# Last feed-forward of a two-layer decoder: VectorE's steps interleaved, and the wide product of three groups computed from split operands

### What does this kernel compute?

```python
logits = jnp.einsum('bsd,ed->bse', x, Wg) + bg
scores = jax.nn.softmax(logits, axis=-1)
topv, topi = jax.lax.top_k(scores, TOP_K)            # TOP_K = 2 of E = 4
w = jnp.sum(jax.nn.one_hot(topi, E, dtype=x.dtype) * topv[..., None], axis=-2)
base = jnp.einsum('bsd,fd->bsf', x, Wi)              # d = 256, f = 1024
lora_low = jnp.einsum('bsd,erd->bser', x, A)
lora = jnp.einsum('bser,efr->bsef', lora_low, B)
h = jax.nn.relu(base[:, :, None, :] + lora)
expert_out = jnp.einsum('bsef,df->bsed', h, Wo)
out = jnp.einsum('bse,bsed->bsd', w, expert_out)
```

### What does the change do?

From the second group on, the wide product is computed from rounded operands: `wi` and the group's transposed inputs `x1T` are each rounded by ScalarE (`_hi`), GpSimd takes the rest (`_lo`), and TensorE multiplies hi with hi, lo with hi and hi with lo, six matmuls in place of two. The weights are split once, during the first group, behind the inputs of the second group in GpSimd's order. On VectorE the three operations that make `h` are taken apart: the sum of step n, the last operation of step n-1, the scaling of step n and the split of step n-2 follow each other. The projection moves from n-2 to n-3, `h_hi` and `h_lo` get four buffers, and side work moves between steps. SBUF of earlier stages is freed ahead of the last one, and the semaphores of one earlier stage are cleared. Uncut parts of the diff:

```diff
         h = ph.sb("h", [128, 2, GT])
-        h_hi, h_lo = ph.sb("h_hi", [128, 3, GT], F32R), ph.sb("h_lo", [128, 3, GT], F32R)
+        h_hi, h_lo = ph.sb("h_hi", [128, 4, GT], F32R), ph.sb("h_lo", [128, 4, GT], F32R)
         wo_hi, wo_lo = ph.sb("wo_hi", [128, FC, D], F32R), ph.sb("wo_lo", [128, FC, D], F32R)
         yT = ph.sb("yT", [128, KC, GT])
 
         result = ph.sb("result", [S, 2, GB, D])
+        wi_hi, wi_lo = ph.sb("wi_hi", [128, KC, F], F32R), ph.sb("wi_lo", [128, KC, F], F32R)
+        x1T_hi, x1T_lo = ph.sb("x1T_hi", [128, 2, KC, GT], F32R), ph.sb("x1T_lo", [128, 2, KC, GT], F32R)
...
+            def split_inputs(g):
+                for c in range(KC):
+                    pool.wait_ge(x1T_hi_ready, KC * (g - 1) + c + 1)
+                    nc.gpsimd.tensor_tensor(x1T_lo[:, g % 2, c], x1T[:, c, g * GT:(g + 1) * GT],
+                                            x1T_hi[:, g % 2, c].bitcast(F32), ALU.subtract).then_inc(x1T_lo_ready, 1)
+
+            split_inputs(1)
+            for n in range(4):
+                c, part = n % 2, slice(n // 2 * 512, n // 2 * 512 + 512)
+                pool.wait_ge(wi_hi_ready, n + 1)
+                nc.gpsimd.tensor_tensor(wi_lo[:, c, part], wi[:, c, part], wi_hi[:, c, part].bitcast(F32), ALU.subtract
+                                        ).then_inc(wi_lo_ready, 1)
+
             for n, g in enumerate((G - 2, G - 1)):
                 group = slice(g * GB, (g + 1) * GB)
                 pool.wait_ge(hot_ready, n + 1)
                 nc.gpsimd.tensor_tensor(one_hot[:, 1, group], one_hot[:, 1, group], one_hot[:, 0, group], ALU.subtract
                                         ).then_inc(one_hot_step, 1)
+                split_inputs(g)
...
-            def activate(n):
-                g, f = divmod(n, FC)
+            def add_change(n):
                 dve.wait_ge(first_ready, n + 1)
                 dve.wait_ge(change_done, n + 1)
-                if f == 0:
-                    dve.wait_ge(rows_ready, g + 1)
-                nc.vector.tensor_tensor(z_second[:, f % 2, :], z_first[:, f % 4, :], change_ps[:, 0, 0:GT], ALU.add
-                                        ).then_inc(h_step, 1)
-                dve.wait_ge(h_step, n * 3 + 1)
-                nc.vector.scalar_tensor_tensor(z_second[:, f % 2, :], z_second[:, f % 2, :], 0.0, ratio_rows[:, g % 2],
-                                               ALU.max, ALU.mult).then_inc(h_step, 1)
-                dve.wait_ge(h_step, n * 3 + 2)
-                nc.vector.scalar_tensor_tensor(h[:, f % 2, :], z_first[:, f % 4, :], 0.0, z_second[:, f % 2, :], ALU.max, ALU.add
-                                               ).then_inc(h_step, 1)
+                since(dve, h_ready, n - 1)
+                nc.vector.tensor_tensor(z_second[:, n % 2, :], z_first[:, n % 4, :], change_ps[:, 0, 0:GT], ALU.add
+                                        ).then_inc(sum_ready, 1)
+
+            def scale_second(n):
+                dve.wait_ge(sum_ready, n + 1)
+                if n % FC == 0:
+                    dve.wait_ge(rows_ready, n // FC + 1)
+                nc.vector.scalar_tensor_tensor(z_second[:, n % 2, :], z_second[:, n % 2, :], 0.0, ratio_rows[:, n // FC % 2],
+                                               ALU.max, ALU.mult).then_inc(scaled_ready, 1)
+
+            def add_first(n):
+                dve.wait_ge(scaled_ready, n + 1)
+                since(dve, h_lo_ready, n - 1)
+                nc.vector.scalar_tensor_tensor(h[:, n % 2, :], z_first[:, n % 4, :], 0.0, z_second[:, n % 2, :], ALU.max, ALU.add
+                                               ).then_inc(h_ready, 1)
 
             def split_h(n):
                 dve.wait_ge(h_hi_ready, n + 1)
-                nc.vector.tensor_tensor(h_lo[:, n % 3, :], h[:, n % 2, :], h_hi[:, n % 3, :].bitcast(F32), ALU.subtract
+                nc.vector.tensor_tensor(h_lo[:, n % 4, :], h[:, n % 2, :], h_hi[:, n % 4, :].bitcast(F32), ALU.subtract
                                         ).then_inc(h_lo_ready, 1)
 
...
-                activate(n)
+                add_change(n)
                 if n >= 1:
-                    split_h(n - 1)
+                    add_first(n - 1)
+                scale_second(n)
+                if n >= 2:
+                    split_h(n - 2)
                 if n == 1:
                     take_gate()
-                if g >= 1 and f in (2, 3):
-                    take_result(g - 1, 2 * f - 4)
-                    take_result(g - 1, 2 * f - 3)
+                if g >= 1 and f in (3, 5):
+                    take_result(g - 1, f - 3)
+                    take_result(g - 1, f - 2)
                 if f == 2 and 1 <= g <= 2:
                     take_shares(g, SHARES[g])
-                if f == 3 and g + 1 < G:
+                if f == (2 if g else 3) and g + 1 < G:
                     mask_low(g + 1)
                 if f == 4 and g + 1 < G:
                     split_low(g + 1)
-                if f == 5 and g < 2:
+                if f == 6 and g < 2:
                     find_best(g, G - 2 + g)
+            add_first(STEPS - 1)
+            split_h(STEPS - 2)
...
             def take_first(g, f):
                 n = g * FC + f
                 act.wait_ge(first_done, n + 1)
-                since(act, h_step, n * 3 - 9)
+                since(act, h_ready, n - 3)
                 nc.scalar.activation(z_first[:, f % 4, :], z_ps[:, f % 2, 0:GT], ACT.Copy).then_inc(first_ready, 1)
 
...
             def round_h(n):
-                act.wait_ge(h_step, 3 * n + 3)
-                if n >= 3:
-                    last_g, last_f = divmod(n - 3, FC)
+                act.wait_ge(h_ready, n + 1)
+                if n >= 4:
+                    last_g, last_f = divmod(n - 4, FC)
                     if last_f < FC - 1:
                         act.wait_ge(h_used, last_g * (FC - 1) + last_f + 1)
                     else:
                         act.wait_ge(yT_done, last_g * KC + KC)
-                nc.scalar.activation(h_hi[:, n % 3, :], h[:, n % 2, :], ACT.Copy).then_inc(h_hi_ready, 1)
+                nc.scalar.activation(h_hi[:, n % 4, :], h[:, n % 2, :], ACT.Copy).then_inc(h_hi_ready, 1)
...
+            def round_wide(n):
+                c, part = n % 2, slice(n // 2 * 512, n // 2 * 512 + 512)
+                nc.scalar.activation(wi_hi[:, c, part], wi[:, c, part], ACT.Copy).then_inc(wi_hi_ready, 1)
+
+            def round_inputs(g):
+                if g == 3:
+                    act.wait_ge(first_done, 2 * FC)
+                for c in range(KC):
+                    nc.scalar.activation(x1T_hi[:, g % 2, c], x1T[:, c, g * GT:(g + 1) * GT], ACT.Copy).then_inc(x1T_hi_ready, 1)
...
-                if g >= 1 and f == 1:
+                if g >= 1 and f == 2:
                     take_yT(g - 1)
                 round_h(n)
                 if f == 0 and 1 <= g <= 2:
                     weigh_shares(g)
+                if f == 1 and g + 1 < G:
+                    round_inputs(g + 1)
+                if g == 0 and 2 <= f < 4:
+                    round_wide(2 * f - 4)
+                    round_wide(2 * f - 3)
...
             def multiply_wide(g, f):
-                since(pe, first_ready, g * FC + f - 1)
+                at = slice(f * 128, (f + 1) * 128)
+                n = g * FC + f
+                since(pe, first_ready, n - 1)
+                if g == 0:
+                    for c in range(KC):
+                        nc.tensor.matmul(z_ps[:, f % 2, 0:GT], wi[:, c, at], x1T[:, c, 0:GT], start=(c == 0), stop=False)
+                    return
+                if g == 1 and f % 4 == 0:
+                    pe.wait_ge(wi_lo_ready, 2 + f // 2)
+                if f == 0:
+                    pe.wait_ge(x1T_lo_ready, KC * g)
                 for c in range(KC):
-                    nc.tensor.matmul(z_ps[:, f % 2, 0:GT], wi[:, c, f * 128:(f + 1) * 128],
-                                     x1T[:, c, g * GT:(g + 1) * GT], start=(c == 0), stop=False)
+                    hi, lo = x1T_hi[:, g % 2, c], x1T_lo[:, g % 2, c]
+                    nc.tensor.matmul(z_ps[:, f % 2, 0:GT], wi_hi[:, c, at], hi, start=(c == 0), stop=False)
+                    nc.tensor.matmul(z_ps[:, f % 2, 0:GT], wi_lo[:, c, at], hi, start=False, stop=False)
+                    nc.tensor.matmul(z_ps[:, f % 2, 0:GT], wi_hi[:, c, at], lo, start=False, stop=False)
...
             def multiply_change(g, f):
                 n = g * FC + f
-                since(pe, h_step, n * 3 - 2)
+                since(pe, sum_ready, n)
...
-                if g >= 1 and f in (2, 3):
-                    transpose_back(g - 1, f - 2)
-                if n >= 2:
-                    project_out(n - 2)
-                if f == 2 and g + 1 < G:
+                if g >= 1 and f in (3, 5):
+                    transpose_back(g - 1, f // 5)
+                if n >= 3:
+                    project_out(n - 3)
+                if f == (1 if g else 2) and g + 1 < G:
```

(28 more changed lines are left out.)

### Where does the old version spend its time?

One profiled execution on the slowest core, in us unless ns is written; L12 is line 12 of the kernel. 1 busy time (PEld: TensorE's weight loads), 2 busy tenths in 40 slices (PEclk: granted clock), 3 DMA queues, 4 the chain that ended last, 5 costly groups with the idle time before them and its releaser, 6 DMA issues. The chain is left out here.

```text
span 1659.3 us, 32375 instructions
## 1 busy us (share of the span) xinstructions
PE 1588.3 (96%) x11462; PEld 1318.4 (79%) x11462; DVE 1098.3 (66%) x2530; ACT 789.5 (48%) x2229; POOL 540.4 (33%) x589
## 2 busy tenths in 40 slices
PE   7999899999999999999999998999999899988997
PEld 6877677888888888888888877999988777655775
DVE  5466577666776766777766664455665488847796
ACT  2355345445454454545545441365512577753532
POOL 1022233433433333343343342445350134345100
PEclk9999999999999999999999998999999999998998
DMA  3000120000000000000002002577420000020000
GB/s 106 26 35 1 57 76 12 11 10 10 10 0 10 10 10 10 10 10 0 10 10 68 1 1 90 176 238 233 160 59 22 26 1 1 2 62 1 1 23 23
DMA packets 48807, 67.44 MB, mean 41 GB/s; under 512 B 11826, under 2 KB 42770, under 8 KB 46034
## 3 DMA queue, kind: packets, MB, share of 16 engines
q1 hardware_dynamic: 47186, 62.66, 11.8%
q0 software_dynamic: 1536, 3.67, 0.7%
HBM read 57.02 MB, written 9.31 MB: 40 GB/s over the span
## 5 line engine op out<-in xcount | busy, mean ns | idle before, releaser
L736 POOL TENSOR_TENSOR l0x_p_even<-l0x_p_even,l0x_inv 112x488 f32<-112x488 f32 x128 | 124.2, 1002 | 318.2 <-DVE l0x_inv L848 318.2
L980 ACT ACTIVATE l0x_p_even<-l0x_p_even,l0x_low 112x488 f32<-112x488 f32 x128 | 88.5, 694 | 146.6 <-DVE l0x_low L838 146.6
L825 DVE TENSOR_TENSOR l0x_kT_lo<-l0x_proj_ps,l0x_kT_hi 128x488 fp32r<-128x488 f32 x128 | 83.8, 665 | 73.0 <-ACT l0x_kT_hi L970 73.0
L736 POOL TENSOR_TENSOR l0f_x<-l0f_x,l0x_inv 112x488 f32<-112x488 f32 x90 | 88.3, 1008 | 104.7 <-DVE l0x_inv L848 104.7
L1133 PE MATMUL l0x_oT_ps<-l0x_pT,l0x_v 122*64 122x112 f32 x2048 | 115.3, 267 | 1.3 <-DVE l0x_pT L844 1.3
L1133 PEld LDWEIGHTS l0x_oT_ps<-l0x_pT,l0x_v 122*64 122x64 f32 x2048 | 101.3, 140 | 16.3 <-issue 11.0
L1095 PE MATMUL l0x_proj_ps<-l0x_wkv_hi,l0x_kvT_hi 128*122 128x512 f32 x256 | 105.8, 413 | 1.5 <-DVE l0x_kvT_lo L807 1.4
L980 ACT ACTIVATE l0f_x<-l0f_x,l0x_low 112x488 f32<-112x488 f32 x90 | 62.3, 693 | 92.0 <-DVE l0x_low L838 92.0
L1086 PE MATMUL l0x_proj_ps<-l0x_kvT_hi,l0x_wkv_hi 128*128 128x488 f32 x256 | 104.6, 408 | 0.0
L1097 PE MATMUL l0x_proj_ps<-l0x_wkv_hi,l0x_kvT_lo 128*122 128x512 f32 x256 | 101.1, 395 | 0.0
L1096 PE MATMUL l0x_proj_ps<-l0x_wkv_lo,l0x_kvT_hi 128*122 128x512 f32 x256 | 100.9, 394 | 0.0
(11 more groups left out here) (431 smaller groups left out, 4447.4 us busy)
## 6 DMA issues: line engine op xcount, KB each, us to landing
l0f_w<-in_l0f_w SPq DMA_DIRECT2D x21, 1024.0 KB, 4.7
l0x_c_rows<-in_ctx SPq DMA_DIRECT2D x16, 375.0 KB
l1x_gram_context<-in_ctx SPq DMA_DIRECT2D x10, 375.0 KB
sorted_x<-l0f_x SPq DMA_DIRECT2D x1, 2816.0 KB, 15.2
l0f_xs<-sorted_x SPq DMA_DIRECT2D x21, 128.0 KB, 2.4
sorted_y<-l0f_z SPq DMA_DIRECT2D x21, 128.0 KB, 2.4
l0f_w<-in_ctx SPq DMA_DIRECT2D x6, 375.0 KB
l0x_wkv<-in_l0x_wkv SPq DMA_DIRECT2D x2, 1024.0 KB, 9.3
```

Source lines behind the costliest of these rows:

```text
L736: nc.gpsimd.tensor_tensor(p_of(j, a, last), p_of(j, a, last), inv[:, j % 2, a:a + 1].broadcast_to([S, KEYS]), ALU.mult).then_inc(pn_ready, 1)
L825: nc.vector.tensor_tensor(kT_lo[:, i, :], proj_ps[:, K_BANK[i], 0:KEYS], kT_hi[:, i, :].bitcast(F32), ALU.subtract).then_inc(k_lo_ready, 1)
L980: nc.scalar.activation(p_of(j, a, last), p_of(j, a, last), ACT.Exp, scale=-1.0, bias=low[:, h:h + 1], accum_out=total[:, h:h + 1]).then_in ...
```

### How long did it take before?

| | |
|---|---|
| time, median of 3 runs | 1658.57 us (1656.12 to 1659.95) |
| profiled execution | 1661.18 us, span 1659.3 us |
| mean granted TensorE clock | 0.985 |
| PE busy, whole span | 1588.3 us (96%) |
| DVE busy, whole span | 1098.3 us (66%) |
| ACT busy, whole span | 789.5 us (48%) |
| POOL busy, whole span | 540.4 us (33%) |
| PE `l1f_z_ps` L2950 (wide product) | 128 records, 54.3 us busy |
| PE `l1f_y_ps` L2998, L2999, L3000 (projection) | 64 records each, 24.8, 24.0, 23.9 us busy |

### Did it help?

The kernel needs nearly the same time, 0.27% less.

| | before | after |
|---|---|---|
| time, median of 9 runs each | 1659.69 us (1656.12 to 1661.09) | 1654.45 us (1653.35 to 1656.78) |
| ratio, 95% interval | | 0.9973 (0.9963 to 0.9983) |
| profiled execution, its span | 1661.18, 1659.3 us | 1653.59, 1651.8 us |
| first change product to the end of the last operation | 117.12 us | 111.98 us |

The kernel is 0.27% faster, 4.5 us of 1659.69 by the ratio (the medians differ by 5.2 us). The two spans differ by 7.5 us, but 2.4 us of that lie ahead of the first change product, where only the clearing of some semaphores is new; this lead-in varied between 1536.1 and 1538.5 us over the six profiles that have that clearing, and took 1538.5 us before. Inside the changed stage the profiles differ by 5.14 us.

What follows compares the result with a forecast made beforehand. TensorE was taken to set the pace: 6.7 us from the product and 1 from waits, less 1 for VectorE's side work and 0.5 at the end, net 6.2 us: 1652.4 us, between 1648.5 and 1656.5.

Steps and rivals of the forecast that it cites:

- The product saves 0.28 us in each of 24 steps, 6.7 us: Later groups, TensorE: six rounded matmuls take 1.23 us instead of 1.51 for the wide product, saving 6.7 us in all.
- The splits on GpSimd should fit beside: GpSimd's new splits were expected to fit beside the other work, with no cost of their own in the sum.
- the way to the other side: First group: GpSimd's splits slow VectorE's four operations by 0.2 us each, 6.4 us lost; 1660 us; 0.21 for within 0.2%.
- The roundings on ScalarE should fit beside: ScalarE's new roundings were expected to fit beside the other work, with no cost in the sum.
- VectorE's side work costs 1 us of the second group's saving: Group after the first: masks, results and the choice of experts bring VectorE close to TensorE, losing 1 us.
- VectorE takes about 2.6 us a step, and the weaving takes no operation away: VectorE: four operations of about 0.65 us each, 2.6 a step against TensorE's new 2.86; weaving removes none.
- Fewer waits for h_lo, 1 us: TensorE: the later projection and the fourth buffer take away waits for h_lo, perhaps 1 us saved.
- one more projection at the end, -0.5 us: End of the stage: one more projection stands open, with VectorE's last operations ahead of it, costing 0.5 us.

### Why was the prediction right, and where it was not?

The main cause of the measured 4.5 us: the wide product of three groups takes 1.22 us as six rounded matmuls where it took 1.51 us as two plain ones, on the engine that sets the pace. It needs VectorE's woven order to show: with the weaving alone undone the kernel was no faster than before by the times. The step from one change product to the next went from 3.14 to 2.87 us. Two kernels in the new order without GpSimd's splits, one with the six rounded matmuls and one with the plain product, differ by 6.60 us in the profiled stage (from the first change product to the end) and by 5.5 us in the median time. About half of that, 3.35 us of the profiled stage, is given back while GpSimd's splits run beside VectorE. The new order with the plain product is 1.89 us shorter in the stage than the kernel before: 6.60 less 3.35 and 1.89 more make the 5.14 us by which the two profiles differ.

- *The product saves 0.28 us in each of 24 steps, 6.7 us.* Right: 0.27 us a step, 6.60 us.
- *The splits on GpSimd should fit beside.* This step failed. GpSimd had the time for them, but they made VectorE's operations with two inputs in SBUF take up to 1.69 us instead of 0.61, and TensorE then waited for VectorE's sum. Leaving them out (and with them the low halves of the result) made the stage 3.35 us and the median time 1.7 us shorter. It was named as the way to the other side, as 0.2 us on each of the 32 operations of the first group, 6.4 us in all, and 1.2 us in the second group; measured were 2.38 and 0.79 us there, from the profiles with and without the splits, and during the splits of the first group five operations lost 0.2 to 1.1 us each, 3.8 us together, while those with an input in PSUM lost nothing. The Trainium skill, "GPSIMD Engine Reference", section "Specifications", says that GpSimd shares its SBUF interfaces with VectorE and contends with VectorE instructions that have two SBUF inputs; by that rule the operations with an input in PSUM should be spared, and the trace agrees, with 0.60 to 0.62 us for them during the same splits. The trace of the kernel before had this to read already, in its first steps, where GpSimd splits `Wo` (start us, us, engine, line, operation, tiles, shape, count):

```profile
1540.48 6.64 POOL L2739 TENSOR_TENSOR l1f_wo_lo<-l1f_wo,l1f_wo_hi 128x256 fp32r<-128x256 f32 x8 [7.71 <-ACT l1f_wo_hi L2906]
1541.01 1.03 DVE L2808 SCALAR_TENSOR_TENSOR l1f_h<-l1f_z_first,l1f_z_second 128x448 f32<-128x448 f32 x1
...
1545.71 0.82 DVE L2805 SCALAR_TENSOR_TENSOR l1f_z_second<-l1f_z_second,l1f_ratio_rows 128x448 f32<-128x448 f32 x1
1546.57 1.04 DVE L2808 SCALAR_TENSOR_TENSOR l1f_h<-l1f_z_first,l1f_z_second 128x448 f32<-128x448 f32 x1
```

- *The roundings on ScalarE should fit beside.* Right in the main: one pair made VectorE wait 1.08 us, and this wait alone, with GpSimd's splits out, left the step at 3.96 us as before. With ScalarE's order changed so that the wait is gone, the stage was 0.70 us shorter, and the kernel took 1654.30 us instead of 1654.45, no difference that can be told from noise.
- *VectorE's side work costs 1 us of the second group's saving.* The size came out (1.24 us saved of 2.2), the reason did not: without GpSimd's splits the eight wide products of the second group save 2.03 us.
- *VectorE takes about 2.6 us a step, and the weaving takes no operation away.* The second half is true and misled: the duration in a row is not the distance between starts. A step of VectorE took 2.38 us by the starts, and the woven one takes 2.13, since no operation then follows directly on its own input. With the weaving alone undone the kernel took 1658.64 us beside 1658.71 for the kernel before: VectorE falls behind in the steps with side work and splits, TensorE waits 4.5 us instead of 1.6 for its sums, and no saving shows in the time. Two effects lie in this, the shorter step and other operations meeting GpSimd's splits; no run separates them.
- *Fewer waits for h_lo, 1 us; one more projection at the end, -0.5 us.* The first had little to take away: before, TensorE's only waits for `h_lo` came behind the last change product, 2.1 us, and 1.6 us are left after. What the later projection did bring is the projection that left the first steps: there the new order with the plain product was 1.18 us shorter. It cost nothing at the end: from the 32nd change product on, the unwoven kernel with the split product and the old order took 10.52 us with three projections still to do, and the one with the later projection 10.53 us with four, since TensorE waits for VectorE's last operations anyway (2.1 us for `h_lo` in the one, 0.9 in the other). The woven order costs 0.8 us there (11.3 us). The kernel before took 12.33 us in its profile, with TensorE's clock lower for most of 4 us there.

The forecast of 1652.4 us was 2 us below the measured median, and that it came so near is in part luck. GpSimd's hold on VectorE, in the sum only as 1 us under another name, took 3.35 us of the stage. The 1 us for waits was there for another reason, 1.18 us in the first steps, and the end of the stage came out 1.0 us shorter where 0.5 us more had been expected, since the clock had fallen in the profile before.

### What carries over to other kernels?

Work put on an idle GpSimd is not free while VectorE is close to the pace: look at which of VectorE's operations take both inputs from SBUF in that stretch, and give the two engines different times or VectorE an operand in PSUM. Where VectorE runs a chain of dependent operations, interleaving two steps shortens it without removing anything. And a saving on the engine that sets the pace counts only as far as the next engine can follow through its worst steps: here the shorter product alone and the new order with the later projection alone were each worth less than 2 us, and both together 4.5. That GpSimd holds VectorE up could be read ahead of the change here, from the steps of the old trace in which both work.

### What did the runs show of the hardware that was not expected?

Two VectorE operations of 128x448 in float32 start 0.65 or 0.66 us apart when the second reads what the first wrote, and 0.53 or 0.54 us apart when it doesn't, with a semaphore wait ahead of each in either case. The Trainium skill, "VectorE: DVE Perf Modes", section "The DRAIN you can't avoid", says of a measured chain of eight copies that a semaphore after each costs nothing extra. Here an operation that waits for the one directly in front and reads its result starts 0.12 us later than one whose wait was met before, and for this kernel the measurement decides; whether the wait or the reading costs it, no run separates.

In the stage of the seven profiles, 59 VectorE operations with both inputs in SBUF start during a subtraction on GpSimd. 55 of them end 0.48 or 0.49 us after the end of that subtraction, and the other four as long after the end of the next one, which began close behind. So the price is what is left of GpSimd's operation when VectorE's starts. VectorE's operation on only 16 partitions was held up as much as those on 128: 1.68 us beside a split on GpSimd, 0.61 without.

TensorE's clock fell in the kernel before in a stretch where it stayed full in the six other profiles. It is the stretch of 4 us that begins 4 us after the last change product, here before and then with the split product alone (us, busy us of PE, PEld, DVE, ACT, POOL with their operations, granted clock, DMA share, GB/s):

```profile
1647.33:1651.33 4.00, 4.00 (x12) 3.37 (x12) 0.62 (x1) 0.45 (x1) 0.00 (x0) 0.60 0.00 0
```

```profile
1646.36:1650.36 4.00, 3.29 (x16) 2.51 (x16) 0.65 (x2) 1.09 (x2) 0.00 (x0) 1.00 0.00 0
```

The order of work is the same in both, and the granted clock is 0.60 in one, most of the stretch at the lower of the two levels (1.2 GHz), and 1.00 in the other; the ends differ by 1.8 us (12.33 and 10.52). TensorE had just waited for `h_lo` in both, 1.20 and 0.90 us in the one and 1.18 and 0.89 us in the other, so these waits alone don't tell when the clock falls. Each kernel has one profile here, so how often its clock falls there stays open, and with it how much of the stage's 5.14 us is due to that.
